# Cross-attention scores from three bf16 parts in 128x32 column tiles, inside a decoder layer on one core

**Profile.** One profiled execution on the slowest core, in us unless ns is written; L12 is line 12 of the kernel. 1 busy time (PEld: TensorE's weight loads), 2 busy tenths in 40 slices (PEclk: granted clock), 3 DMA queues, 4 the chain that ended last, 5 costly groups with the idle time before them and its releaser, 6 DMA issues. The chain is left out here.

```text
span 351.2 us, 6751 instructions
## 1 busy us (share of the span) xinstructions
PE 292.6 (83%) x2077; PEld 171.5 (49%) x2077; DVE 178.0 (51%) x533; ACT 174.4 (50%) x250; POOL 130.1 (37%) x161
## 2 busy tenths in 40 slices
PE   2745699999998999999999999999931079999980
PEld 1614454455545555545546545444421047877760
DVE  1244523447637656656764772533266005667761
ACT  1202266765765666666667665775700114454440
POOL 4024407216315524623723631520032002667674
PEclk9999899999999999999999999999985558999997
DMA  6108998187079059139229308100070022300000
GB/s 177 30 26 214 397 278 193 39 231 160 2 204 203 1 142 236 31 108 245 51 45 266 77 30 233 26 15 2 0 200 17 7 62 63 79 22 30 21 25 6
DMA packets 32383, 36.82 MB, mean 105 GB/s; under 512 B 3409, under 2 KB 24404, under 8 KB 32224
## 3 DMA queue, kind: packets, MB, share of 16 engines
q1 hardware_dynamic: 29216, 32.66, 36.4%
q0 software_dynamic: 1248, 2.14, 1.9%
q10 hardware_dynamic: 1888, 1.64, 1.7%
HBM read 25.00 MB, written 11.88 MB: 105 GB/s over the span
## 5 line engine op out<-in xcount | busy, mean ns | idle before, releaser
L505 ACT ACTIVATE p<-psS 128x1024 f32<-128x1024 f32 x128 | 131.0, 1024 | 67.3 <-PE psS L369 66.8
L369 PE MATMUL psS<-qst,kst 128*128 128x512 f32 x256 | 94.4, 451 | 0.0
L369 PE MATMUL psO<-p,vaug 128*32 128x256 f32 x1024 | 81.8, 391 | 0.4 <-ACT p L505 0.4
L369 PEld LDWEIGHTS psS<-qst,kst 128*128 128x128 f32 x256 | 38.7, 190 | 52.1 <-issue 49.0
L753 POOL TENSOR_SCALAR qst<-qrep,weights_sb 128x1024 fp32r<-128x1024 f32 x32 | 35.4, 1120 | 5.4 <-DMA qrep<-q_parts 5.4
L369 PEld LDWEIGHTS psO<-p,vaug 128*32 128x32 f32 x1024 | 20.2, 108 | 35.0 <-issue 19.3
L768 POOL DMA_INDIRECT slots<-x2s,slot x16 | 16.5, 1029 | 43.1 <-DVE slot L112 40.7
L732 POOL TENSOR_TENSOR xb<-xrow,bias_rows_sb 128x256 f32<-128x256 f32 x8 | 5.9, 736 | 61.0 <-DMA xrow<-x 61.0
L1269 POOL DMA_INDIRECT out<-y,xs x23 | 23.8, 1037 | 5.2 <-issue 5.2
L1141 DVE TENSOR_TENSOR hid<-silu,psU 128x352 f32<-128x352 f32 x23 | 12.0, 522 | 23.6 <-ACT silu L1240 23.6
L1265 POOL TENSOR_TENSOR rstd<-ve,half 128x1 f32<-128x1 f32 x23 | 13.0, 567 | 26.2 <-DVE ve L1158 26.0
(11 more groups left out here) (140 smaller groups left out, 418.9 us busy)
## 6 DMA issues: line engine op xcount, KB each, us to landing
kst<-k_parts SPq DMA_DIRECT2D x32, 256.0 KB, 5.5
k_parts<-ksplit SPq DMA_DIRECT2D x8, 512.0 KB, 3.7
qrep<-q_parts SPq DMA_DIRECT2D x32, 128.0 KB, 3.5
gu<-gate_up SPq DMA_DIRECT2D x1, 2816.0 KB, 12.5
ctxb<-ctxT SPq DMA_DIRECT2D x8, 256.0 KB, 6.6
q_parts<-qsplit SPq DMA_DIRECT2D x8, 256.0 KB, 2.6
xs<-slots SPq DMA_DIRECT2D x23, 66.0 KB, 1.8
outputs_and_sums<-oS SPq DMA_DIRECT2D x20, 64.0 KB, 2.5
```

Of the source, the lines that this page charges most:

```text
L369: return nc.tensor.matmul(out_, l, r, start=start, stop=stop, **k)
L505: nc.scalar.activation(p2[:, c % NP2, :], psS[:, c % 2, :], ACT.Exp, scale=SCALE, bias=-CEILING).then_inc(probs_ready, 1)
```

**Old kernel.**

| | before |
|---|---|
| median of 3 runs | 351.63 us (349.76 to 352.74) |
| profiled execution, own time | 352.99 us |
| span in the profile | 351.2 us |
| TensorE matmul busy | 292.6 us, 83% |
| ScalarE busy | 174.4 us, 50%; 131.0 us of it the 128 exponentials of 1.024 us each |
| VectorE busy | 178.0 us, 51% |
| GpSimd busy | 130.1 us, 37%; 35.4 us of it the masks on q |
| score matmuls | 256 of 451 ns mean |
| value products | 1024 of 391 ns mean |

**Reference program.**

```python
x = _layernorm(x + self_attention(x))
q = (queries @ Wq + bq).reshape(B, L, H, E)       # B 8, L 256, H 16, E 8
k = (keys @ Wk + bk).reshape(B, S, H, E)          # S 512
v = (values @ Wv + bv).reshape(B, S, H, E)
scores = jnp.einsum('blhe,bshe->bhls', q, k)
A = jax.nn.softmax(scale * scores, axis=-1)
V = jnp.einsum('bhls,bshd->blhd', A, v)
x = _layernorm(x + V.reshape(B, L, H * E) @ Wo + bo)
x = _layernorm(x + experts(x))
```

**Change tried.** q and k are each split into three bf16 parts (high, middle, low) instead of two fp32r parts: VectorE writes the high part and an fp32 rest, GpSimd writes the middle part and then the low one from the rest. The heads are laid out as 8 pairs in two halves of 64 rows. The stationary side has 8 blocks of 8 rows in each half (three of the high part of k, three of the middle one, two of the low one), the moving side the parts of q that go with them. The zero places of qst are written once at the start and never again, so the masks on GpSimd go away. Each score matmul of 128 output rows becomes four of 32 output rows, at four column positions, with the same 512 moving columns. The parts travel in 13 transfers a batch (three out, four for qst, six for kst) instead of 10. In SyncE's order the rows of x are asked for at the head of a batch, and the outputs come back (oT) before the parts go out. The weights and biases of q and k are permuted on the host to match.

```diff
+NP = 3
+K_PARTS = (0, 0, 0, 1, 1, 1, 2, 2)
+U = H // 2
...
-    qsplit = sb("qsplit", [P, 2, S], F32R)
-    ksplit = sb("ksplit", [P, 2, SC], F32R)
-    sq = sb("sq", [P, S], F32R)
-    sk = sb("sk", [P, SC], F32R)
-    kst = sb("kst", [P, 2, G, SC], F32R)
-    qrep = sb("qrep", [P, G, S])
-    qst = sb("qst", [P, 2, G, J, S], F32R)
+    qsplit = sb("qsplit", [P, NP, S], BF16)
+    ksplit = sb("ksplit", [P, NP, SC], BF16)
+    qrest = sb("qrest", [P, S])
+    krest = sb("krest", [P, SC])
+    sq = sb("sq", [P, S], BF16)
+    sk = sb("sk", [P, SC], BF16)
+    kst = sb("kst", [P, 2, U, SC], BF16)
+    qst = sb("qst", [P, 2, U, 2, S], BF16)
...
-    qd = nc.dram_tensor("q_parts", [2, P, S], F32).ap()
-    kd = nc.dram_tensor("k_parts", [2, P, SC], F32).ap()
+    qd = nc.dram_tensor("q_parts", [2, NP, P // 2, S], BF16).ap()
+    kd = nc.dram_tensor("k_parts", [NP, P, SC], BF16).ap()
...
-                if isinstance(i, int) and i < 0:
-                    sp.wait_ge(xb_ready, i + 2)
-                    load_rows(i + 2)
+                sp.wait_ge(xb_ready, i + 2)
+                load_rows(i + 2)
...
-                q = 1 - p
-
-                for n in (number("k2", i), number("q2", i), 64 * (i + 1), 16 * (i + 2), CH * i, 64 * i, i - 1, number("v2", i)):
+                for n in (i + 2, QD_IN * (i + 2), KD_IN * (i + 2), QST_IN * (i + 1), KST_IN * (i + 1), CH * i, 64 * i, i - 1, number("v2", i)):
                     sp.compute_val(n)
-
-                if not isinstance(i, int) or i >= 0:
-                    sp.wait_ge(kst_in, 64 * (i + 1))
-                    sp.wait_ge(qrep_in, 64 * (i + 1))
-                sp.wait_ge(taken[BANK["q2"]], number("q2", i))
-                sp.dma_start(qd.rearrange("c p s -> p c s"), qsplit[:].bitcast(F32)).then_inc(qd_in, 16)
-                sp.wait_ge(taken[BANK["k2"]], number("k2", i))
-                sp.dma_start(kd.rearrange("c p s -> p c s"), ksplit[:].bitcast(F32)).then_inc(kd_in, 16)
             if "y2" in steps and "T0" not in steps:
                 sp.wait_ge(o_out, 64 * i)
                 if not isinstance(i, int) or i > 1:
                     sp.wait_ge(aT_ready, i - 1)
                 sp.dma_start(oT[:], od.rearrange("(n e) g j s -> (e g j) n s", n=2)).then_inc(att_in, 16)
-            if "qk1" in steps and (not isinstance(i, int) or i >= 0):
-                sp.wait_ge(xb_ready, i + 2)
-                load_rows(i + 2)
             if "k2" in steps:
-                sp.wait_ge(qd_in, 16 * (i + 2))
+                q = 1 - p
                 if not isinstance(i, int) or i >= 0:
-                    sp.wait_ge(qst_ready, i + 1)
-                for c in range(4):
-                    sp.dma_start(qrep[32 * c:32 * c + 32],
-                                 qd[c // 2].rearrange("(g r) s -> r g s", g=G)).then_inc(qrep_in, 16)
-                sp.wait_ge(kd_in, 16 * (i + 2))
+                    sp.wait_ge(qst_in, QST_IN * (i + 1))
+                sp.wait_ge(qlow_ready, i + 2)
+                for half in range(2):
+                    sp.dma_start(qd[half].rearrange("n p s -> p n s"), qsplit[64 * half:64 * half + 64]).then_inc(qd_in, 16)
+                if not isinstance(i, int) or i >= 0:
+                    sp.wait_ge(kst_in, KST_IN * (i + 1))
+                sp.wait_ge(klow_ready, i + 2)
+                sp.dma_start(kd.rearrange("n p s -> p n s"), ksplit[:]).then_inc(kd_in, 16)
+                sp.wait_ge(qd_in, QD_IN * (i + 2))
+                if isinstance(i, int) and i == -1:
+                    sp.wait_ge(qst_cleared, 1)
                 if not isinstance(i, int) or i >= 1:
                     sp.wait_ge(scores_done, CH * i)
-                for c in range(4):
-                    sp.dma_start(kst[32 * c:32 * c + 32, q].bitcast(F32),
-                                 kd[c % 2].rearrange("(g r) s -> r g s", g=G)).then_inc(kst_in, 16)
+                for half in range(2):
+                    rows = qd[half].rearrange("n (e u) s -> (n e) (u s)", u=U)
+                    at = 64 * half
+                    sp.dma_start(qst[at:at + 2 * NP * E, q, :, half, :],
+                                 rows.unsqueeze(0).broadcast_to([2, NP * E, U * S])).then_inc(qst_in, 16)
+                    at += 2 * NP * E
+                    sp.dma_start(qst[at:at + 2 * E, q, :, half, :], rows[0:2 * E]).then_inc(qst_in, 16)
+                sp.wait_ge(kd_in, KD_IN * (i + 2))
+                for half in range(2):
+                    at = 64 * half
+                    for part in range(NP):
+                        n = K_PARTS.count(part)
+                        rows = kd[part:part + 1, 64 * half:64 * half + 64].rearrange("o (e u) s -> o e (u s)", u=U)
+                        sp.dma_start(kst[at:at + n * E, q].rearrange("p u s -> p (u s)"),
+                                     rows.broadcast_to([n, E, U * SC])).then_inc(kst_in, 16)
+                        at += n * E
                 if not isinstance(i, int) or i + 2 < B:
...
-                pe.wait_ge(kst_in, 64 * (i + 1))
-                pe.wait_ge(qst_ready, i + 1)
+                pe.wait_ge(kst_in, KST_IN * (i + 1))
+                pe.wait_ge(qst_in, QST_IN * (i + 1))
             if c >= 2 or not isinstance(i, int) or i > 0:
                 pe.wait_ge(probs_ready, CH * i + c - 1)
             for jj in range(J // 2):
-                last = mm(psS[:, c % 2, jj * 2 * S:(jj + 1) * 2 * S], kst[:, p, g, kt * P:(kt + 1) * P],
-                          qst[:, p, g, 2 * jj:2 * jj + 2, :])
+                u = J // 2 * g + jj
+                for n in range(P // 32):
+                    last = mm(psS[32 * n:32 * n + 32, c % 2, jj * 2 * S:(jj + 1) * 2 * S],
+                              kst[:, p, u, kt * P + 32 * n:kt * P + 32 * n + 32], qst[:, p, u], tile_position=(0, 32 * n))
             last.then_inc(scores_done, 1)
...
-        def split(name, i, dst, n, bias, high_ready):
+        def split(name, i, dst, rest, n, bias, high_ready):
             bank = read(name, i)
             V.tensor_scalar(dst[:, 0, :], bank[:, 0:n], bias, None, ALU.add).then_inc(high_ready, 1)
             dve.wait_ge(high_ready, i + 2)
-            took(name, V.scalar_tensor_tensor(dst[:, 1, :], bank[:, 0:n], bias, dst[:, 0, :].bitcast(F32),
-                                              ALU.add, ALU.subtract))
+            took(name, V.scalar_tensor_tensor(rest[:], bank[:, 0:n], bias, dst[:, 0, :], ALU.add, ALU.subtract))
...
+                wait_apart(pool, w, taken[BANK["q2"]], number("q2", i))
+                Q.tensor_copy(qsplit[:, 1, :], qrest[:]).then_inc(qmid_ready, 1)
+                wait_apart(pool, w, qmid_ready, i + 2)
+                Q.tensor_tensor(qsplit[:, 2, :], qrest[:], qsplit[:, 1, :], ALU.subtract).then_inc(qlow_ready, 1)
+                wait_apart(pool, w, taken[BANK["k2"]], number("k2", i))
+                Q.tensor_copy(ksplit[:, 1, :], krest[:]).then_inc(kmid_ready, 1)
+                wait_apart(pool, w, kmid_ready, i + 2)
+                Q.tensor_tensor(ksplit[:, 2, :], krest[:], ksplit[:, 1, :], ALU.subtract).then_inc(klow_ready, 1)
                 if not isinstance(i, int) or i >= 0:
                     for name in ("nq", "nk"):
                         pool.wait_ge(filled[BANK[name]], number(name, i, 1))
-                pool.wait_ge(khigh_ready, i + 2)
-                Q.tensor_tensor(sk[:], ksplit[:, 0, :].bitcast(F32), ksplit[:, 0, :].bitcast(F32), ALU.mult).then_inc(sk_ready, 1)
-                pool.wait_ge(qhigh_ready, i + 2)
-                Q.tensor_tensor(sq[:], qsplit[:, 0, :].bitcast(F32), qsplit[:, 0, :].bitcast(F32), ALU.mult).then_inc(sq_ready, 1)
+                Q.tensor_tensor(sk[:], ksplit[:, 0, :], ksplit[:, 0, :], ALU.mult).then_inc(sk_ready, 1)
+                Q.tensor_tensor(sq[:], qsplit[:, 0, :], qsplit[:, 0, :], ALU.mult).then_inc(sq_ready, 1)
...
-                pool.wait_ge(qrep_in, 64 * (i + 2))
-                if not isinstance(i, int) or i >= 1:
-                    wait_apart(pool, w, scores_done, CH * i)
-                for j in range(J):
-                    last = Q.tensor_scalar(qst[:, 1 - p, :, j, :], qrep[:], w["place"][:, j:j + 1], 1.0, ALU.mult, ALU.mult)
-                last.then_inc(qst_ready, 1)
...
+        Q.memset(qst[:].rearrange("p b u h s -> p (b u h s)").bitcast(F32), 0.0).then_inc(qst_cleared, 1)
...
+    half, element, pair = p // (P // 2), p // U % E, p % U
+    by_pair = (2 * pair + half) * E + element
...
+        + [b("attn", "q")[:, None], b("attn", "k")[:, None], b("xattn", "q")[by_pair, None], b("xattn", "k")[by_pair, None],
+           b("attn", "v")[:, None]]
...
+        [W("attn", "v").T, W("attn", "o"), W("xattn", "q")[:, by_pair], W("xattn", "k")[:, by_pair], W("xattn", "v"),
```

(42 more changed lines are left out.)

**Outcome.** The edit cost 34.0% of the run time.

The changed kernel takes 471.4 us (median of 4, 468.6 to 472.8) against 351.9 us: a ratio of 1.340, interval 1.331 to 1.349. It is slower by 119 us, far outside the range given. Some executions of a kernel ran 1.5% or more above its fastest and are left out of the times compared here.

A forecast was written before the change was run, and what follows sets the result against it. The prediction took TensorE, never resting in the batch loop, to bound the kernel through the order of its matmuls. 128 chunks at 0.12 us less, about 15 us off 351.9 us, gave 336 us, range 324 to 349.

The forecast's parts named there:

- the operands off the path: Ahead of a batch's scores: operands complete 5.9 us early, the keys' longer way eating part; 1 or 2 us once, before batch 0.
- The rival: In the batch loop: keys' chain later than the last chunk, TensorE waiting some 2 us in 8 batches; about 358 us; slower 0.11.
- the sum on TensorE: In the batch loop: 128 chunks, plain or with a step, each about 0.12 us shorter, about 15 us in all.
- column tiles: Scores in the value products' 32-column tiles: value products to scores loses its wait; plain chunk 1.23 to about 1.1 us.

**Why the prediction was wrong.**

**The main cause.** The forecast was 336 us, 324 to 349; the kernel took 471.4. It lost 119 us because its loads of the score operands were written with the copies of a part as outermost dimension (3 or 2), and so only 2 or 3 of the 16 DMA engines carried most of them. TensorE waited 123.2 us in 8 places for k's copies, while the DMA share fell to 0.11 (1.8 engines, 43 GB/s). A regrouping of this kind alone, 2 parts outermost, put into the kernel before, took it to 438.1 us, with a DMA share of 0.13 (2.1 engines) while k's loads ran; as many transfers of the same bytes with 32 rows outermost left it at 353.2 us. With each copy sent apart, 8 rows to a transfer of k, the changed kernel took 396.2 us; with the copies turned into runs of 24, 24 and 16 rows it took 349.4 us, everything else kept.

The Trainium skill states this on the page "DMA: Bandwidth & Descriptors", section "Why a DMA increments its semaphore by 16 and not by 1": a transfer uses the largest number of engines, up to 16, that divides the slowest dimension of both its sides. The traces agree with it by their counts of how often k's loads raised their semaphore. Where the rule gives 16 engines it was 16 times for each load (1024 for 64 loads with 32 rows outermost). Where it gives fewer it was that number and one more: 3 for 2 parts outermost (192 for 64), 9 for 8 rows (1152 for 128). The changed kernel's count fits too: 176 for its 48 loads of k, which is 4 for each of 32 with 3 copies and 3 for each of 16 with 2. The same page of the Trainium skill, section "Specifications", gives about 27 GiB/s for one engine; the 24 GB/s for each busy engine here are somewhat less.

**The step that failed: the loads of the operands were given no time of their own.** The prediction put the operands off the path: they had been complete 5.9 us before their scores, the keys' longer way would eat part of that, and a delay of 1 or 2 us might show once. It counted six transfers in and left what each takes as it was, though the size of their outermost dimension stood in the diff. k's loads were issued 17.9 us into the batch instead of 8.1, behind q's loads, and the last of them released TensorE 22.6 us after the first was issued; before, all had landed within an estimated 9.5 us of that at most (1.80 us of issuing, then 3.9 to 7.7 us for each to land). The 5.9 us were also not k's slack: they were counted from the end of the masks on q, which the change removes.

**The rival was named for the wrong reason and at the wrong price.** Late keys were given as the way to a slower end, by GpSimd's work and six transfers, at 2 us a batch and 358 us. By its own terms that sum does not come out: 8 batches at 2 us with little gain make about 368 us. GpSimd was done 5.3 us into the batch. The wait was 15.7 us in a batch inside the loop. A late operand has no bound of a few us: once the slack is gone, the whole excess shows in every batch.

**How the 119 us add up.** The first scores started 27.4 us later (66.9 against 39.5 us), and from first to last scores 305.6 us passed against 213.8. A batch inside the loop (192.16 to 235.41 us) took 43.2 us: 25.5 as in a late batch with the transfers mended, 15.7 of waiting, and about 1.8 because the granted clock fell to 0.50, the lower of its two levels, 1.2 GHz, while TensorE stood idle, and TensorE began again at it (from the batch's first scores to the value products after its projections 4.83 us, against 3.01 without the wait).

**Right in size, by luck: the sum on TensorE.** The forecast was 0.12 us less for each of 128 chunks, 15 us in all. With the transfers mended and q landing in runs of 4 KB instead of 512 B, a batch with its operands in time took 25.5 us against 27.4 before: 1.9 us, or 0.12 for each of 16 chunks. That kernel took 342.5 us, inside the range that the changed kernel missed, and 10.5 us under the kernel before beside it. The rest of the 15 went at the start, where the first scores began 2.4 us later than before, and in the first batches, which took 26 to 27.5 us. It was luck, since another part of the change earned it than the one that had been reckoned.

**Wrong: what earns it.** The prediction credited column tiles, which would take away the wait between value products and scores. They do (0.45 instead of 0.57 us), but scores to step then costs 0.55 us, where a full-width bf16 matmul needs 0.45. Only in the few chunks without a step do tiles shorten TensorE's part (0.87 against 1.11 us), and after one of these the value products waited 0.33 us for the exponential. With scores at full width and all else kept, the kernel took 348.7 us against 349.4 with tiles, and with q in 4 KB runs and the experts' weights later 343.8 against 343.5. The gain comes with the bf16 operands: a pair of full-width score matmuls takes 0.60 us instead of 0.73. That its weight loads (98 ns instead of 188 for 128 columns) are the reason fits, but was not tested apart.

**What stays open.** Whether q and k in two bf16 parts would do was not tried, nor why the first batches stay slower with the transfers mended.

**What to carry to other kernels.**

Before a transfer is priced by its bytes, read the outermost dimension of both its sides: a broadcast of 2 or 3 copies there leaves most DMA engines idle, and a low DMA share (0.11 here) beside a long wait for DMA is its mark. Put rows outermost, as many as there are (here 8 rows gave 396.2 us, 24 and 16 rows 349.4), and turn the order of blocks so that copies become runs of rows. When slack is spent in a pipelined loop, price the late end as well as the early one, for each batch.

**What was not expected of the hardware.**

- A transfer on few engines also holds the queue that issues it: a transfer of 16 rows took 4.55 us to issue behind one of two copies, and 0.60 us once the copies were apart.
- The length of the landed runs counted for 7 us: six transfers of q took 4.6 us to issue in runs of 512 B and 2.65 us in runs of 4 KB, and the kernel went from 349.4 to 342.5 us.
- A bf16 weight load showed 97 ns for 32 columns and 98 ns for 128, so cutting one load of 128 columns into four did not make each of them shorter.
- One order in SyncE's queue was worth 25 us: with the transfers mended, the reload of the outputs after the parts instead of ahead of them took the kernel from 349.4 to 374.8 us, since the reload then stood behind the low part of k.
